# Cross attention on eight cores: transposes by row halves, loads in contiguous pieces on two queues, a tile's stages in another order, most value tiles copied by VectorE

## The chip, the cores and the metric

One Trainium2 chip, eight cores, one launch. Each core has TensorE (PE in the profile, its weight loads PEld), VectorE (DVE), ScalarE (ACT), GpSimd (POOL), SyncE (SP, here only a DMA queue), and 16 DMA engines. The metric is the device time of the slowest core in microseconds. The cores exchange nothing: core i computes 128 of the 1,024 rows of the output, from its own rows of x and the whole context of its batch.

## The reference

```python
x, ctx = (2, 512, 256), (2, 1024, 256)          # float32
wq, wk, wv = (256, 16 * 64); wo = (16 * 64, 256)
normed = x * rsqrt(mean(x ** 2, -1) + 1e-6) * norm_w
q, k, v = split_heads(normed @ wq), split_heads(ctx @ wk), split_heads(ctx @ wv)
attn = softmax(einsum("bhqd,bhkd->bhqk", q, k), axis=-1)      # no scale, 16 heads of 64
out = x + merge_heads(einsum("bhqk,bhkd->bhqd", attn, v)) @ wo
```

## The kernel before

A core holds Q = 128 query rows, KV = 1,024 keys, D = 256, 16 heads. Two heads make a **tile** of 128 columns of the projections; there are eight tiles, t = 0 to 7. Products whose inputs must keep float32 precision are made as three products of a high and a low part (`SPLIT`, `split_product`): ScalarE casts the high part (the `hi` copies), VectorE or GpSimd subtracts it from the original to give the low part (`lo`). The context comes in four quarters `c_raw[:, i]` of 256 keys, and each is split this way into `c_hl`.

The order of the work is written out by hand. `plan` (lines 129 to 150) is a list of named pieces, and every engine walks this one list and does its own share of each piece, in that order and with no reordering between them:

- `("c", i)`, `("wk", i)`, `("wv", g)`, `("wo", i)`: the split of a loaded piece. `("x",)`: the squares of x on ScalarE, the inverse root on GpSimd, the scaled x on VectorE. `("X",)`: its transpose on PE, and the scaling by norm_w on the way out.
- `("Q", g)`: queries of four tiles. `("K", t, h)`: keys of tile t, half h of the 1,024 keys, 12 matmuls of 512 columns a tile. ScalarE casts the high part of K from PSUM, VectorE makes the low part.
- `("V", ...)`: a unit of values, one PSUM bank. Values of column group g (256 columns = four heads) are needed by the value products of tiles 2g and 2g + 1. For groups 0 and 1 a unit here is one block of 128 keys by 512 columns; for groups 2 and 3 it is two blocks by 256 columns. ScalarE copies each unit to `v`.
- `("S", t)`: scores of both heads into PSUM tiles S[0] and S[1], head j in the row half j of the array. `("E", h)`: VectorE's maximum (it stands under "S"), ScalarE's exponential with its sum. `("N", h)`: VectorE's reciprocal and scaling.
- `("T", h, i)`: half i of a head's eight 128x128 transposes of the probabilities; a unit is one bank, and ScalarE copies it to `probs_T`, which has two buffers, by the tile's parity.
- `("PV", t)`: 16 value products, two heads in two column halves. ScalarE casts the high part of the context tile, VectorE makes the low part and so frees the bank. `("O",)`, `("OM",)`, `("OL",)`: output product of tiles 0 to 5, 6 and 7.

Four PSUM banks (`AUX`) go round among all units X, Q, K, V, T, PV and O in the order of the plan. A unit waits until the previous unit in its bank has been copied out (`before`, `freed`).

In the steady state a tile's **stage** on PE, counted from its scores, is S(t), PV(t-1), K(t+1), the transposes of head 2t, V, the transposes of head 2t+1, then the next S. The last two such stages have a second V unit ahead of K. The scores of a tile thus stand a whole stage ahead of its value product, with two buffers of `probs_T`.

All loads are issued by SP, in one queue, before anything else: wk 0, c 0, c 1, wv 0, wv 1, x, norm_w, c 2, c 3, wq 0, wk 1, wk 2, wv 2, wq 1, wk 3, wv 3, wo. A piece of wk, wv, wq or the context is, in DRAM, a strip of a wider row of each partition.

Of the kernel before, what the change touches and what calls it, by code (L numbers as in the profile page):

```python
# [7 lines left out]
def cross_attention_program(nc, x, nw_in, ctx_in, wq, wk, wv, wo, out):  # L8
# [19 lines left out]
    NT = wk.shape[1]  # L28
# [12 lines left out]
    with ctx:  # L41
# [3 lines left out]
        def sem(name):  # L45
# [3 lines left out]
        xres = sb("xres", [P, D], fp32)  # L49
        nw = sb("nw", [P, DC], fp32)  # L50
# [22 lines left out]
        probs_T = sb("probs_T", [P, 2, 2, KT, Q], fp32)  # L73
# [12 lines left out]
        ld_nw = sem("ld_nw")  # L86
# [21 lines left out]
        aux_free = [sem(f"aux_free{i}") for i in range(NA)]  # L108
# [19 lines left out]

        v_first = [("V", 0, WV_FIRST, k, 1) for k in range(KT)]
        v_rest = [("V", g, 1, k, 2) for g in range(WV_FIRST, VQ) for k in range(0, KT, 2)]  # L130
        plan = [("wk", 0), ("c", 0), ("c", 1), *(("wv", g) for g in range(WV_FIRST)), ("x",), ("c", 2), ("c", 3),
                ("K", 0, 0), v_first[0], ("X",), v_first[1], v_first[2], ("wk", 1), ("Q", 0), ("K", 0, 1), ("wk", 2),
                v_first[3], ("S", 0), ("E", 0), ("E", 1), ("N", 0), ("N", 1), v_first[4], v_first[5],
                ("wv", 2), ("K", 1, 0), ("K", 1, 1), v_first[6]]
        SPLITS = {1: [("wk", 3)], 2: [("wv", 3)], 4: [("wo", 0)], 5: [("wo", 1)]}
        Q1_SLOT = 2
        V_PER_SLOT = [0, 1, 1, 1, 1, 2, 2]
        for t in range(NT):
            T = [[("T", 2 * t + j, i) for i in range(KH)] for j in range(2)]
            K = [("K", t + 1, i) for i in range(KH)]  # L140
            scores = ("S", t + 1)
            softmax = [("E", 2 * t + 2), ("E", 2 * t + 3), ("N", 2 * t + 2), ("N", 2 * t + 3)]
            if t == 0:
                plan += [*T[0], v_first[7], *T[1], scores, *softmax]
            elif t < NT - 1:
                V = [v_rest.pop(0) for _ in range(V_PER_SLOT[t])]
                plan += [("PV", t - 1), *([("Q", 1)] if t == Q1_SLOT else []), *V[:-1], *K, *SPLITS.get(t, []),
                         *T[0], V[-1], *T[1], scores, *softmax]
            else:
                plan += [("PV", t - 1), ("O",), *T[0], *T[1], ("OM",), ("PV", t), ("OL",)]  # L150
# [6 lines left out]
        held = number("O")  # L157
        others = [(held + 1 + m) % NA for m in range(NA - 1)]
        BANKS = [n % NA if n <= held else others[(n - held - 1) % (NA - 1)] for n in range(len(UNITS))]

        def bank(n):
            return AUX[BANKS[n]]

# [16 lines left out]

        block = ctx.enter_context(nc.Block())

        @block.sync
        def _(sp):
            def load_c(i):
                sp.dma_start(c_raw[:, i], ctx_in[:, i]).then_inc(ld_c[i], 16)  # L186

            def load_wk(i):
                a, b = WK_GROUPS[i]
                sp.dma_start(wk_raw[:, a:b], wk[:, a:b]).then_inc(ld_wk[i], 16)  # L190

# [350 lines left out]
```

## Time and profile before

| | |
|---|---|
| median of 3 runs | 114.18 us (112.5 to 115.72) |
| the profiled execution | 113.26 us |
| its span, slowest core (5) | 111.5 us; the cores from 109.3 to 111.5 |
| PE busy | 102.0 us (91%) |
| PE weight loads busy | 87.3 us (78%) |
| VectorE busy | 52.9 us (47%) |
| ScalarE busy | 65.1 us (58%) |
| GpSimd busy | 13.3 us (12%) |
| loads from HBM | 5.37 MB, all within the first 23 us |

The span runs from the first to the last instruction of a core; the execution's time has a little more around it. PE's busy time is that of matmuls whose ends are modelled: a recorded matmul reaches past the start of the next. "Busy" of PEld counts time in which at least one weight load ran.

### The profile page before, as it was taken

Reading aid. Unit: us, or ns where it says so; the run is one execution under the profiler, and the core shown is the slowest. Engines: PE = TensorE matmul, PEld = TensorE weight load, DVE = VectorE, ACT = ScalarE, POOL = GpSimd, SP = SyncE. Lnnn points to the kernel's source line nnn. Section 1 sums busy time; section 2 is a strip of 40 time slices with the busy share of each in tenths; the row PEclk is TensorE's granted clock in tenths of the full one; section 3 lists DMA queues with packets and bytes.
Section 4 is the critical chain, followed back from the end, with each engine's and each line's share of the span. In section 5 each row is a group of like instructions: output and inputs, shape, how many; then the busy total and the mean of one; then the engine's idle time right before and its main releaser. Section 6 shows DMA issues by size and latency. Waiting matters only on the chain.

```text
span 111.5 us, 1971 instructions; the slowest of 8 cores (109.3 to 111.5 us)
## 1 busy us (share of the span) xinstructions
PE 102.0 (91%) x806; PEld 87.3 (78%) x806; DVE 52.9 (47%) x85; ACT 65.1 (58%) x123; POOL 13.3 (12%) x16
## 2 busy tenths in 40 slices
PE   4835499999999999999999999999999999999970
PEld 4724478968887789798978887897989798979960
DVE  0122770229540784388229807843862386238311
ACT  4133834365966379384847763793849384728610
POOL 2000300251130005100400000044004300000000
PEclk9996559999999999999999999999999999999999
DMA  2889999900000000000000000000000000000001
GB/s 62 112 129 295 329 272 345 376 15 0 0 0 0 0 0 6 0 3 0 3 6 0 0 0 6 0 0 0 0 6 0 0 0 0 0 6 0 0 0 47
DMA packets 2600, 5.62 MB, mean 50 GB/s; under 512 B 416, under 2 KB 928, under 8 KB 2464
## 3 DMA queue, kind: packets, MB, share of 16 engines
q1 hardware_dynamic: 2592, 5.51, 17.2%
q8 instruction: 6, 0.10, 0.4%
q14 instruction: 2, 0.02, 0.1%
HBM read 5.37 MB, written 0.13 MB: 49 GB/s over the span
## 4 chain that ended last, share of the span: by engine, by line
PE 86%; DMA 8%; DVE 1%; SPq 1%; issue 1%; ACT 1%
PE ps L398 41%; PE ps L495 14%; PE ps L484 13%; PE ps L473 11%; DMA wv_raw<-wv 8%; PE ps L432 3%; PE ps L407 3%; SPq L186 1%; DVE wv_hl L326 1%; ACT wv_hl L293 1%; PE ps L424 0%; DVE osb L389 0%; SPq L190 0%; DVE ctx_hl L326 0%; ACT ctx_hl L321 0%
## 5 line engine op out<-in xcount | busy, mean ns | idle before, releaser
L377 DVE TENSOR_REDUCE minus_max<-ps 128x1 f32<-128x1024 f32 x16 | 18.8, 1219 | 27.3 <-PE ps L473 27.3
L398 PE MATMUL ps<-wv_hl,c_hl 128*128 128x256 f32 (+1 forms) x144 | 27.5, 340 | 1.6 <-DVE wv_hl L326 1.6
L273 ACT ACTIVATE probs<-ps,minus_max 128x1024 f32<-128x1024 f32 x16 | 17.9, 1118 | 17.2 <-DVE minus_max L377 17.2
L398 PE MATMUL ps<-c_hl,wk_hl 128*128 128x512 f32 (+1 forms) x108 | 25.0, 381 | 3.1 <-DVE c_hl L326 3.1
L398 PEld LDWEIGHTS ps<-wv_hl,c_hl 128*128 128x128 f32 x144 | 21.7, 198 | 4.4 <-DVE wv_hl L326 1.8
L398 PEld LDWEIGHTS ps<-c_hl,wk_hl 128*128 128x128 f32 x108 | 18.9, 196 | 7.1 <-issue 2.8
L278 ACT COPY probs_T<-ps 128x512 f32<-128x512 f32 x32 | 17.2, 600 | 1.0 <-PE ps L484 1.0
L484 PE MATMUL ps<-ident,probs 128*128 128x128 f32 x128 | 16.5, 273 | 0.0
L495 PEld LDWEIGHTS ps<-probs_T,v 128*64 128x64 f32 x256 | 13.8, 137 | 2.7 <-issue 2.5
L495 PE MATMUL ps<-probs_T,v 128*64 128x128 f32 x256 | 15.8, 276 | 0.0
L484 PEld LDWEIGHTS ps<-ident,probs 128*128 128x128 f32 x128 | 14.6, 140 | 1.1
L326 DVE TENSOR_TENSOR k_hl<-ps,k_hl 128x512 fp32r<-128x512 f32 x16 | 11.0, 689 | 6.0 <-ACT k_hl L261 5.8
L261 ACT CAST k_hl<-ps 128x512 fp32r<-128x512 f32 x16 | 9.4, 591 | 7.2 <-PE ps L398 7.1
L473 PE MATMUL ps<-k_hl,q_hl 64*128 64x512 f32 x96 | 13.3, 408 | 0.0
L278 ACT COPY v<-ps 128x512 f32<-128x512 f32 x16 | 9.4, 592 | 6.7 <-PE ps L398 6.6
L345 DVE TENSOR_SCALAR probs<-probs,rec 128x1024 f32<-128x1024 f32 x16 | 12.1, 754 | 0.6
L473 PEld LDWEIGHTS ps<-k_hl,q_hl 64*128 64x128 f32 x96 | 8.4, 184 | 3.0 <-issue 1.5
L236 POOL TENSOR_TENSOR wo_hl<-wo_raw,wo_hl 128x1024 fp32r<-128x1024 f32 x2 | 4.8, 2386 | 27.1 <-ACT wo_hl L297 27.1
L236 POOL TENSOR_TENSOR wk_hl<-wk_raw,wk_hl 128x768 fp32r<-128x768 f32 (+1 forms) x3 | 4.4, 1465 | 21.2 <-ACT wk_hl L290 21.2
L414 PE MATMUL ps<-ident 128*128 128x128 f32 x16 | 3.8, 431 | 1.5 <-POOL ident L226 1.5
L283 ACT CAST c_hl<-c_raw 128x512 fp32r<-128x512 f32 x4 | 2.5, 618 | 4.3 <-DMA c_raw<-ctx 4.3
L414 PEld LDWEIGHTS ps<-ident 128*128 128x128 f32 x16 | 3.5, 330 | 1.5 <-POOL ident L226 1.5
(34 smaller groups left out, 47.3 us busy)
## 6 DMA issues: line engine op xcount, KB each, us to landing
c_raw<-ctx SPq DMA_DIRECT2D x4, 256.0 KB, 6.1
wv_raw<-wv SPq DMA_DIRECT2D x4, 256.0 KB, 8.5
wq_raw<-wq SPq DMA_DIRECT2D x2, 512.0 KB, 8.0
wo_raw<-wo SPq DMA_DIRECT2D x1, 1024.0 KB, 10.8
wk_raw<-wk SPq DMA_DIRECT2D x2, 384.0 KB, 8.7
wk_raw<-wk SPq DMA_DIRECT2D x2, 128.0 KB, 5.1
xres<-x SPq DMA_DIRECT2D x1, 128.0 KB, 8.4
out<-osb SPq DMA_DIRECT2D x1, 128.0 KB, 1.7
```

Of the source, the lines that this page charges most:

```text
L236: nc.gpsimd.tensor_tensor(dst, raw, hi.bitcast(fp32), ALU.subtract).then_inc(done, 1)
L261: nc.scalar.copy(k_hl[:, 0, t % 2, cols], bank(n)).then_inc(k_hi, 1)
L273: nc.scalar.activation(probs[:, h % 2], S[h % 2].rearrange("p b k -> p (b k)"), ACT.Exp, bias=minus_max[:, h:h + 1], accum_out=den[:, h:h ...
L278: nc.scalar.copy(dst, src).then_inc(aux_free[BANKS[n]], 1)
L326: return nc.vector.tensor_tensor(dst, raw, hi.bitcast(fp32), ALU.subtract)
L345: nc.vector.tensor_scalar(probs[:, h % 2], probs[:, h % 2], rec[:, h:h + 1], None, ALU.mult).then_inc(pn_ready, 1)
L377: nc.vector.tensor_reduce(minus_max[:, h:h + 1], S[h % 2].rearrange("p b k -> p (b k)"), AX.X, ALU.max, negate=True).then_inc(max_done, 1)
L398: last = mm(dst, lhs(l, c), rhs(r, c), start=(m == 0), stop=(m == len(terms) - 1))
L414: mm(AUX[NA - 1][:, 0:P], ident[:], ident[:], start=True, stop=True)
L473: last = mm(S[j][:, half], q_hl[rows(j), l, t], k_hl[rows(j), r, t % 2, BANK * half:BANK * half + BANK], start=(m == 0), stop=(m == len(SP ...
L484: last = nc.tensor.transpose(bank(n)[:, Q * m:Q * m + Q], probs[:, h % 2, P * k:P * k + P], ident[:])
L495: last = mm(bank(n)[rows(j), 0:Q], v[:, k, P * t + DK * j:P * t + DK * j + DK], probs_T[:, t % 2, j, k], start=(k == 0), stop=(k == KT - 1))
```

## The change

Six things are done at once.

1. **Transposes by row halves.** A 128x128 transpose becomes two, each of 64 query rows by 128 keys, out as 128x64: query rows 0 to 63 into one bank, 64 to 127 into another. A head thus fills both its banks together with its last transposes; unit `("T", h, 0)` issues nothing. `probs_T` has one buffer instead of two, and its copies wait for the value product of the tile before.
2. **Loads.** The host lays out each piece of wq, wk, wv and the context as one contiguous block; norm_w travels as two more columns of x. ScalarE's queue issues wk 0, wv 0 and x, behind its table load, SP's the rest, the four context quarters first.
3. **Order of a stage**: T, S, K, V, PV. Between the two exponentials of a tile stand the casts of the keys of the tile after.
4. **Values**: all units are two blocks of keys by 256 columns; those of groups 1 to 3 are copied by VectorE.
5. **The start**: one context quarter at a time, with a quarter of the keys (`KP`, `K`) and a value unit of that quarter. GpSimd now makes the low part of wv 1.
6. **The end**: S(7), O, PV(6), T(7), OM, PV(7), OL; the last head's transposes go to the banks of S[0]. One more warm-up product (9).

```diff
-        v_first = [("V", 0, WV_FIRST, k, 1) for k in range(KT)]
...
+        def scores(t):
+            return [("S", t), *E(2 * t), *K(t + 1), *E(2 * t + 1)]
...
+        plan = [("wk", 0), ("c", 0), ("KP", 0), ("wv", 0), *V(0, 0), ("c", 1), ("K", 0, 0), *V(0, 2), ("x",), ("c", 2),
+                ("KP", 1), *V(0, 4), ("c", 3), ("K", 0, 1), ("X",), ("Q", 0), ("wk", 1), *V(0, 6), ("wv", 1),
+                *scores(0), ("wk", 2), *V(1, 0, 2),
+                *T(0), *scores(1), ("wv", 2), *V(1, 4), ("PV", 0),
...
+                *T(5), *scores(6), *V(3, 4, 6), ("PV", 5),
+                *T(6), ("S", 7), *E(14), *E(15), ("O",), ("PV", 6), *T(7), ("OM",), ("PV", 7), ("OL",)]
...
+        last = number("T", NH - 1, 0)
+        BANKS = [n % NA for n in range(last)] + [NA, NA + 1, (last + 1) % NA]
...
+            nc.scalar.preload_act_table(ACT.Exp)
+            load_wk(act, 0)
+            load_wv(act, 0)
+            act.dma_start(x_and_nw[:], x_nw).then_inc(ld_x, 16)
...
-                    tiles = slice(KT // KH * half, KT // KH * (half + 1))
-                    evacuate(n, probs_T[:, t % 2, j, tiles], bank(n).rearrange("p (k q) -> p k q", q=Q))
+                    if t >= 1 and j == 0 and half == 0:
+                        act.wait_ge(*ready(number("PV", t - 1)))
+                    evacuate(n, probs_T[:, j, :, rows(half)], bank(n).rearrange("p (k q) -> p k q", q=DK))
...
+                if what == "V" and i[0] > 0:
+                    g, k = i
+                    n = number("V", g, k)
+                    dve.wait_ge(*ready(n))
+                    nc.vector.tensor_copy(v[:, k:k + 2, VW * g:VW * (g + 1)],
+                                          bank(n).rearrange("p (k m) -> p k m", k=2)).then_inc(aux_free[BANKS[n]], 1)
...
-                    for m in range(KT // KH):
-                        k = KT // KH * half + m
-                        last = nc.tensor.transpose(bank(n)[:, Q * m:Q * m + Q], probs[:, h % 2, P * k:P * k + P], ident[:])
-                    last.then_inc(aux_ready, 1)
+                    pe.wait_ge(pn_ready, h + 1)
+                    for k in range(KT):
+                        for q in range(2):
+                            last = nc.tensor.transpose(bank(n - 1 + q)[:, DK * k:DK * k + DK],
+                                                       probs[rows(q), h % 2, P * k:P * k + P], ident[rows(q), rows(q)])
+                            if k == KT - 1:
+                                last.then_inc(aux_ready, 1)
```

What the new plan does to the engines is seen in their instruction orders. First PE, two neighbouring stages in the middle of the program; L398 is `split_product` (keys and values), L484 the transposes, L473 the scores, L495 the value product. Before, stages 5 and 6:

```order
L473 MATMUL ps<-k_hl,q_hl 128x512 x12
L495 MATMUL ps<-probs_T,v 64x128 x16
L398 MATMUL ps<-wv_hl,c_hl 128x256 x12
L398 MATMUL ps<-c_hl,wk_hl 128x512 x12
L484 MATMUL ps<-ident,probs 128x128 x8
L398 MATMUL ps<-wv_hl,c_hl 128x256 x12
L484 MATMUL ps<-ident,probs 128x128 x8
L473 MATMUL ps<-k_hl,q_hl 128x512 x12
```

After (L408, L499, L486, L513 are the same four), two stages:

```order
L499 MATMUL ps<-ident,probs 128x64 x32
L486 MATMUL ps<-k_hl,q_hl 128x512 x12
L408 MATMUL ps<-c_hl,wk_hl 128x512 x12
L408 MATMUL ps<-wv_hl,c_hl 128x256 x24
L513 MATMUL ps<-probs_T,v 64x128 x16
L499 MATMUL ps<-ident,probs 128x64 x32
L486 MATMUL ps<-k_hl,q_hl 128x512 x12
L408 MATMUL ps<-c_hl,wk_hl 128x512 x12
L408 MATMUL ps<-wv_hl,c_hl 128x256 x24
L513 MATMUL ps<-probs_T,v 64x128 x16
```

The transposes of both heads moved together, in front of the scores; the value product moved from behind the scores to the end of the stage, right ahead of the next tile's transposes.

Second ScalarE at the start of the program, up to the first queries. Before:

```order
L290 ACT_TABLE_LOAD
L290 CAST wk_hl<-wk_raw 128x256
L283 CAST c_hl<-c_raw 128x512 x2
L293 CAST wv_hl<-wv_raw 128x512 x2
L286 ACTIVATE square,ssq<-xres 128x256
L283 CAST c_hl<-c_raw 128x512 x2
L261 CAST k_hl<-ps 128x512
L278 COPY v<-ps 128x512 x3
L290 CAST wk_hl<-wk_raw 128x256
L267 CAST q_hl<-ps 128x512
```

After:

```order
L295 CAST wk_hl<-wk_raw 128x256
L288 CAST c_hl<-c_raw 128x512
L298 CAST wv_hl<-wv_raw 128x512
L283 COPY v<-ps 128x2x256
L288 CAST c_hl<-c_raw 128x512
L266 CAST k_hl<-ps 128x512
L283 COPY v<-ps 128x2x256
L291 ACTIVATE square,ssq<-x_and_nw 128x256
L288 CAST c_hl<-c_raw 128x512
L283 COPY v<-ps 128x2x256
L288 CAST c_hl<-c_raw 128x512
L266 CAST k_hl<-ps 128x512
L272 CAST q_hl<-ps 128x512
```

The casts of the second, third and fourth context quarter (c_hl) each moved behind the copy of a value unit (v); before, all four stood ahead of every copy.

Third VectorE in one stage of the new program: the two maxima, the two scalings (L348) around the low parts of the keys, then the two value copies (L356), then the low part of the context tile.

```order
L387 TENSOR_REDUCE minus_max<-ps 128x1 x2
L346 RECIPROCAL rec<-den 128x1
L348 TENSOR_SCALAR probs<-probs,rec 128x1024
L329 TENSOR_TENSOR k_hl<-ps,k_hl 128x512 x2
L346 RECIPROCAL rec<-den 128x1
L348 TENSOR_SCALAR probs<-probs,rec 128x1024
L356 COPY v<-ps 128x2x256 x2
L329 TENSOR_TENSOR ctx_hl<-ps,ctx_hl 128x128
```

The value copies are new on this engine, and stand between the second scaling and the context tile's low part.

## Rows read from the trace of the kernel before

**Rows 1.** Cores, the slowest one's span and clock.
```profile
core 5: 111.5 us, clock 0.969
```

**Rows 2.** The page's shares of the chain that ended last, by engine.
```profile
PE 86%; DMA 8%; DVE 1%; SPq 1%; issue 1%; ACT 1%
```

**Rows 3.** Groups by shape on TensorE (PE) and its weight loads (PEld): busy, mean.
```profile
L484 PE MATMUL ps<-ident,probs 128*128 128x128 f32 x128 | 16.5, 273 | 0.0
L484 PEld LDWEIGHTS ps<-ident,probs 128*128 128x128 f32 x128 | 14.6, 140 | 1.1
L432 PEld LDWEIGHTS ps<-xnT,wq_raw 128*128 128x128 f32 x32 | 3.8, 191 | 0.3 <-issue 0.2
L473 PEld LDWEIGHTS ps<-k_hl,q_hl 64*128 64x128 f32 x96 | 8.4, 184 | 3.0 <-issue 1.5
```

**Rows 4.** Timeline, PE in tiles 3 to 7: start, length, engine, line, operation.
```profile
65.84 1.66 PE L473 MATMUL ps<-k_hl,q_hl 64*128 64x512 f32 x12
...
75.47 1.66 PE L473 MATMUL ps<-k_hl,q_hl 64*128 64x512 f32 x12
...
77.06 1.97 PE L495 MATMUL ps<-probs_T,v 128*64 128x128 f32 x32
...
78.96 1.69 PE L398 MATMUL ps<-wv_hl,c_hl 128*128 128x256 f32 x12
...
80.49 2.91 PE L398 MATMUL ps<-c_hl,wk_hl 128*128 128x512 f32 x12
...
83.24 1.03 PE L484 MATMUL ps<-ident,probs 128*128 128x128 f32 x8
...
97.56 1.66 PE L473 MATMUL ps<-k_hl,q_hl 64*128 64x512 f32 x12
```

**Rows 5.** Timeline, softmax of one tile on DVE and ACT.
```profile
67.53 2.36 DVE L377 TENSOR_REDUCE minus_max<-ps 128x1 f32<-128x1024 f32 x2 [3.48 <-PE ps L473]
...
68.79 1.12 ACT L273 ACTIVATE probs<-ps,minus_max 128x1024 f32<-128x1024 f32 x1 [2.16 <-DVE minus_max L377]
...
70.23 0.75 DVE L345 TENSOR_SCALAR probs<-probs,rec 128x1024 f32<-128x1024 f32 x1
```

**Rows 6.** Timeline, a value unit on PE and its copy on ACT.
```profile
30.58 1.52 PE L398 MATMUL ps<-wv_hl,c_hl 128*128 128x512 f32 x6
...
32.14 0.59 ACT L278 COPY v<-ps 128x512 f32<-128x512 f32 x1 [0.77 <-PE ps L398]
```

**Rows 7.** Timeline, the start up to the first scores.
```profile
7.96 0.62 ACT L283 CAST c_hl<-c_raw 128x512 fp32r<-128x512 f32 x1 [1.53 <-DMA c_raw<-ctx]
...
8.61 0.69 DVE L326 TENSOR_TENSOR c_hl<-c_raw,c_hl 128x512 fp32r<-128x512 f32 x1 [1.46 <-ACT c_hl L283]
...
11.61 0.41 ACT L286 ACTIVATE square<-xres 128x256 f32<-128x256 f32 x1
...
12.55 2.90 PE L398 MATMUL ps<-wv_hl,c_hl 128*128 128x512 f32 x6 [1.56 <-DVE wv_hl L326]
...
13.17 0.35 DVE L359 TENSOR_SCALAR xn<-xres,rstd 128x256 f32<-128x256 f32 x1 [0.73 <-POOL rstd L233]
...
15.91 0.61 DVE L368 TENSOR_SCALAR xnT<-ps,nw 128x128 f32<-128x128 f32 x2 [0.59 <-PE ps L424]
...
20.70 0.59 ACT L267 CAST q_hl<-ps 128x512 fp32r<-128x512 f32 x1 [0.89 <-PE ps L432]
...
21.32 0.69 DVE L326 TENSOR_TENSOR q_hl<-ps,q_hl 128x512 fp32r<-128x512 f32 x1 [4.79 <-ACT q_hl L267]
...
23.41 1.65 PE L473 MATMUL ps<-k_hl,q_hl 64*128 64x512 f32 x12
```

**Rows 8.** The page's slices, 2.79 us each: granted clock, then loads.
```profile
PEclk9996559999999999999999999999999999999999
...
GB/s 62 112 129 295 329 272 345 376 15 0 0 0 0 0 0 6 0 3 0 3 6 0 0 0 6 0 0 0 0 6 0 0 0 0 0 6 0 0 0 47
```

**Rows 9.** Timeline, the last product; before it PE waits for the last context tile.
```profile
108.23 0.62 PE L407 MATMUL ps<-wo_hl,ctx_hl 128*128 128x256 f32 x3 [0.68 <-DVE ctx_hl L326]
```

More of the change, by code:

```diff
@@ L135, in cross_attention_program, with V @@
[L135 to L150, printed above, removed]
+        def V(g, *tiles):
+            return [("V", g, k) for k in tiles]
@@ L409, in output, with keys @@
                 return last
+            def keys(t, h, first, quarters):
+                part = slice(first, first + quarters)
+                return split_product(bank(number("K", t, h)).rearrange("p (g k) -> p g k", k=KW)[:, part],
+                                     lambda l, c: wk_hl[:, l, t, c],
+                                     lambda r, c: c_hl[:, r, KQ // KH * h + part.start:KQ // KH * h + part.stop, c], DC)
             pe.wait_ge(const, 2)
@@ L434, in _ @@
                     last.then_inc(aux_ready, 1)
+                elif what == "KP":
+                    h = i[0]
+                    if before(number("K", 0, h)) is not None:
+                        pe.wait_ge(*freed(before(number("K", 0, h))))
+                    pe.wait_ge(wk_lo[0], 1)
+                    pe.wait_ge(c_lo, KQ // KH * h + 1)
+                    keys(0, h, 0, 1)
                 elif what == "K":
                     t, h = i
-                    if h == 0:
+                    if t == 0:
+                        pe.wait_ge(c_lo, KQ // KH * (h + 1))
+                        keys(0, h, 1, 1).then_inc(aux_ready, 1)
+                    else:
                         pe.wait_ge(wk_lo[group_of(WK_GROUPS, t)], 1)
-                    dst = bank(n).rearrange("p (g k) -> p g k", k=KW)
-                    per = KQ // KH
-                    for m in range(per if t == 0 else 1):
-                        if t == 0:
-                            pe.wait_ge(c_lo, per * h + m + 1)
-                            part = slice(m, m + 1)
-                        else:
-                            part = slice(0, per)
-                        last = split_product(dst[:, part], lambda l, c: wk_hl[:, l, t, c],
-                                             lambda r, c: c_hl[:, r, per * h + part.start:per * h + part.stop, c], DC)
-                    last.then_inc(aux_ready, 1)
+                        keys(t, h, 0, KQ // KH).then_inc(aux_ready, 1)
                 elif what == "V":
-                    g, groups, first, tiles = i
+                    g, first = i
                     if first == 0:
-                        for group in range(g, g + groups):
-                            pe.wait_ge(wv_lo[group], 1)
-                    for m in range(tiles):
+                        pe.wait_ge(wv_lo[g], 1)
+                    for m in range(2):
                         group, k = divmod(first + m, KW // P)
@@ L520, in by_columns, with by_groups @@
     def by_columns(w, width):
-        return np.ascontiguousarray(w.reshape(D // P, P, w.shape[1] // width, width).transpose(1, 2, 0, 3))
+        return np.ascontiguousarray(w.reshape(D // P, P, w.shape[1] // width, width).transpose(2, 1, 0, 3)).reshape(
+            w.shape[1] // width, P, D // P * width)
+    def by_groups(w, groups):
+        tiles = by_columns(w, P)
+        return np.concatenate([tiles[a:b].transpose(1, 0, 2).ravel() for a, b in groups])
+    BANK = 512
     shared = {
-        "norm_w": np.ascontiguousarray(nw.reshape(D // P, P).T),
-        "wq": by_columns(wq, P),
-        "wk": by_columns(wk, P),
+        "wq": by_groups(wq, [(i, i + BANK // ROWS) for i in range(0, INNER // P, BANK // ROWS)]).reshape(
+            INNER * ROWS // P // BANK, P, -1),
+        "wk": by_groups(wk, WK_GROUPS),
         "wv": by_columns(wv, VW),
```

135 lines of the change are left out of this document (64 added, 71 removed).

## The prediction

> **What bounds the kernel now.** I read the spans of the cores first, then the page's chain, then the groups by shape, then the timeline of one tile and of the start. The slowest core's span is 111.5 us [rows 1]; the profiled execution took 113.26 us, so 1.76 us lie around it. The chain is 86% TensorE, with 8% of DMA in front [rows 2]: from 12.55 us [rows 7] PE works without a gap of note. The reader is to see two stretches. Up to the first scores at 23.41 us [rows 7] the kernel waits for loads and for their splits; from there to the end (88.1 us) PE's own work is the time. A tile's stage is steady: scores to scores took 9.63 us with one value unit (65.84 to 75.47), and 11.05 us with two (97.56 less 75.47, two stages) [rows 4]. In a stage with two, PE has 1.59 us of scores, 1.90 of value product, two value units of 1.53, 2.75 of keys and two heads of transposes. A recorded PE piece ends some 0.16 us after the next one starts (78.96 + 1.69 against 80.49), so a head's eight transposes hold PE for 1.03 - 0.16 = 0.87 us [rows 4].
>
> **Transposes.** Before: 128 of 128x128, one head 0.87 us, 109 ns each. Now 16 per head, each 64 rows in and 64 columns streamed, two of them in different row halves and different banks. No row shows this form. From above: if nothing overlaps and each costs what a whole one does, 16 x 109 ns = 1.74 us a head. From below: two halves at once, and half the columns streamed, 8 x 55 ns = 0.44 us. Two rows speak for the low end. The score loads (64 rows, 128 columns) are 96 of 184 ns = 17.7 us of work in 8.4 us of busy time, so two run side by side; the transposes' loads are 128 x 140 = 17.9 us in 14.6, hardly so [rows 3]. And a transpose's load took 140 ns where the plain load of the same 128 columns in the same type took 191 [rows 3], so the load is not what sets 109 ns; the streamed columns are, and they halve. I take 0.45 us. The middle, 0.87, is two halves at once behind one load each at the old pace.
>
> The Trainium skill (TensorE: Matmul & The Clock Gate, section LDWEIGHTS (loading the stationary operand)) speaks against this part: a weight load costs its columns over 1.2, whatever the rows, so 107 ns for 128 columns, and halving the rows would leave a pair at that price, 0.87 us a head at best; the sum would then be rival A's. The trace half agrees: 140 against 191 ns puts the transposing load below that rule.
>
> **The stage in its new order**, counted from the start of scores S(t+1) at 0. S ends at 1.6. Keys 2.75, plus 0.15, my estimate for leaving the half-row shape: 4.5. Two value units: 7.5. Value product: 9.4. Then transposes of the next tile. Who releases them? DVE's two maxima start 1.69 after S began (67.53 less 65.84), the first exponential at 2.95, its scaled row is ready at 5.15 (70.23 + 0.75 less 65.84) [rows 4, 5]. Now ScalarE's two key casts (0.6 each) stand between the exponentials, so the second starts at 5.35, and its row is ready at 7.6; covered in every stage but the first. The value copies move from ScalarE to DVE behind it: 8.2 and 8.85. This takes 12 x 0.6 = 7 us off ScalarE and puts them on DVE; both have room, so it is worth nothing itself. But a new wait appears. A head now needs two of the four banks, and the second head's second bank is the value product's, free only after high and low part: in the trace 0.68 us after the product's recorded end [rows 9]. So the second head starts at 9.4 + 0.16 + 0.68 = 10.25 while the first is done at 9.85: 0.4 us idle. Stage: 10.7 us, against 11.05. With one value unit 7.9 + 0.84 + 0.45 = 9.2 against 9.63. With the second queries, 11.05. The first stage waits for two DVE copies (8.9) and takes 9.35. Sum from S(0) to S(7): 9.35 + 9.2 + 11.05 + 4 x 10.7 = 72.4, against 97.56 - 23.41 = 74.15: **gain 1.75 us**, where 14 heads x 0.42 = 5.9 us of PE work went away. (The value units of tiles 0 to 3 are 256 wide now, 1.53 instead of 1.36 to 1.42 us each; four of them lie here and are counted.)
>
> **The end.** Scores 7 at 0, ended 1.6, output product to 3.95, value product 6 to 5.85, first head 6.3, second 6.75. With a single buffer of transposed rows ScalarE starts its four copies at 6.5 and ends them at 8.7; the last value product, begun at once before, starts then. It ends at 10.8; before it ended at 108.23 - 0.68 - 97.56 = 10.0 [rows 4, 9]: **loss 0.8 us**.
>
> **The start.** Order on PE: keys quarter, values, keys quarter, values, each needing its own piece of the context, and on ScalarE the copy of each value unit now stands before the cast of the next piece. So PE cannot go on until its own last unit is copied. From recorded end to copy 0.04 (30.58 + 1.52 against 32.14) [rows 6], plus 0.16; copy 0.54 to 0.59; cast to low part 0.65 and low part 0.69 [rows 7]; 0.06 to PE: a gap of 2.14 us, twice. In the third the square stands between, and DVE takes the scaled x before the low part: from the square to the end of that 13.17 + 0.35 - 11.61 = 1.9, so 3.3 us. Chain from the first value unit: 1.5, gap 2.14, keys and values 2.27, gap 3.3, 2.27, gap 2.14, keys 0.77, x transposes and scaling 1.3, queries 1.75, cast and low part with 0.2 before them 1.57 (20.70, 21.32 and 23.41 show its parts) [rows 7] = 19.1 us. Before, the same work from 12.55 to 23.41 took 10.9 us, cold clock and one quarter of keys less apart.
>
> When does it begin? It needs the first quarter of the context, the first keys' and values' weights, while the other queue brings the second quarter: 0.9 MB. At core 5's pace (62, 112, 129, 295 GB/s in slices of 2.79 us) [rows 8] they are in at 8.6, split by 10.0. At the later slices' 330 GB/s from the second slice on they are in at 5.0, split by 6.4. The two queues share the same engines; contiguous pieces and the 1 KB list of scales gone (one issue less, no tiny packets) may help. I take 9.0, nearer the row. Then the clock: after the gaps of the start it fell towards half (1.2 instead of 2.4 GHz) in the slices from 8.4 to 19.5 us, and six value matmuls took 2.90 us instead of 1.52 [rows 6 to 8]. The chain holds 6.8 us of PE work between gaps as long; all cold is +6.8, none 0; I take 1.4, since its bursts are longer than before. First scores: 9.0 + 19.1 + 1.4 = 29.5, against 23.41: **loss 6.1 us**.
>
> **Sum.** 111.5 + 6.1 - 1.75 + 0.8 = 116.65, plus 1.76: 118.4 us. The median of before, 114.18, is 0.9 above its profiled run; I add nothing for that, so the ends lean up.
>
> **Rivals.**
> A, the pair of halves keeps 109 ns: for it the load rule above, against it the 140 ns. The heads then cover the bank wait: stages 9.8, 9.6, 11.5, 4 x 11.15 = 75.5, end 0.9 worse: from S(0) on 90.4 instead of 88.1. 29.5 + 90.4 + 1.76 = 121.7 us.
> B, the loads held the start and now come early (6.4), clock full: first scores 25.5, 112.65, 114.4 us: no change that can be told. For it: 112 and 129 GB/s in the second and third slice, against 376 later [rows 8], leave room. Against: the 19.1 us do not hang on loads.
> C, faster: the bank wait and the late copies do not bite, because the value product's two parts are done within the first head, and PE keeps its whole 5.9 + 0.8 us: 81.4 from S(0) on. With S(0) at 27.7 this is 110.9 us. It decides as soon as S(0) lies under 28.7. Against it: 0.68 us in rows 9 is longer than a head.
> D, the halves' loads run one after the other: 1.74 us a head, some 12 us over A, 134 us; against it the overlapping score loads.
>
> **How the numbers follow.** Forecast 0.50, A 0.17, B 0.16, C 0.12, D 0.05. A change of under 2% (111.9 to 116.5 us) cannot be told from none. Faster: C, 0.12. Same: B and the forecast's low edge with early loads, 0.24. Slower: 0.64. The range leaves out C, D and the coldest start: 112.8 to 123.0.
>
> **What would show it.** Right: first scores near 29 us on the slowest core, three PE gaps of 2 to 3.5 us before them, ended by the low part of the context; transposes x16 recorded near 0.6 us; 0.3 to 0.5 us of PE idle in the middle of each tile's transposes; 2 us before the last value product, ended by ScalarE. Wrong: gaps under 1 us in the start, transposes of a head at 0.87 or more, stages under 10.3 us.

## The result and the profile after

The changed kernel took 125.23 us (median of 4 runs, 124.41 to 132.15), the kernel before 113.8 in the same sessions. The run of 132.15 us fell into a slower state of the chip, in which the cores of one die had a lower clock, and the ratios here and below leave such runs out. The ratio is 1.1076, with a 95% interval of 1.0996 to 1.1157: 11% slower. The forecast was slower, at 118.4 us and no more than 123.0. It was wrong in size, and the measured time lies outside its range.

Spans and granted clocks of two cores of the changed kernel, the slowest and one of the fastest:

```profile
core 6: 122.6 us, clock 0.884
core 7: 119.5 us, clock 0.943
```

Against [rows 1] the slowest span grew from 111.5 to 122.6 us, 11.1 us. The mean granted clock fell from 0.969 to 0.884. The page's chain, and its slices (3.07 us each here) of granted clock and of loads:

```profile
PEclk9995555555569999999999999999999999999998
...
GB/s 48 261 254 325 354 332 179 0 0 0 5 0 0 0 0 5 0 0 0 8 3 0 0 5 0 0 0 5 0 0 0 5 0 0 5 0 0 0 5 43
...
PE 75%; issue 16%; ACT 3%; DVE 2%; POOL 1%; POOLq 0%; DVEq 0%; ACTq 0%
```

The loads are faster than before: 261 and 254 GB/s in the second and third slice, where [rows 8] had 112 and 129. But the granted clock is at half in eight slices, the fourth to the eleventh, where before it was at half in two and close to it in a third [rows 8], and "issue" is 16% of the chain: PE stood still in the start. (The chain counts the time from 1.5 to 18.3 us as one wait for nothing that it can name; the timeline below says what PE waited for.)

The timeline of PE in the start of the changed kernel (start, length, engine, line, operation, and in brackets the idle time before and who ended it). L408 is keys and values, L439 the transposes of x, L447 the queries, L486 the scores:

```profile
6.49 0.95 PE L408 MATMUL ps<-c_hl,wk_hl 128*128 128x256 f32 x6 [0.88 <-DVE c_hl L329]
8.44 2.67 PE L408 MATMUL ps<-wv_hl,c_hl 128*128 128x256 f32 x12 [1.01 <-DVE wv_hl L329]
13.03 1.65 PE L408 MATMUL ps<-c_hl,wk_hl 128*128 128x256 f32 x6 [1.92 <-DVE c_hl L329]
14.48 2.76 PE L408 MATMUL ps<-wv_hl,c_hl 128*128 128x256 f32 x12
20.40 1.62 PE L408 MATMUL ps<-c_hl,wk_hl 128*128 128x256 f32 x6 [3.16 <-DVE c_hl L329]
21.82 2.76 PE L408 MATMUL ps<-wv_hl,c_hl 128*128 128x256 f32 x12
26.59 1.62 PE L408 MATMUL ps<-c_hl,wk_hl 128*128 128x256 f32 x6 [2.01 <-DVE c_hl L329]
28.01 0.63 PE L439 MATMUL ps<-ident,xn 128*128 128x128 f32 x2
30.22 3.75 PE L447 MATMUL ps<-xnT,wq_raw 128*128 128x128 f32 x16 [1.58 <-DVE xnT L378]
33.62 2.76 PE L408 MATMUL ps<-wv_hl,c_hl 128*128 128x256 f32 x12
36.31 1.66 PE L486 MATMUL ps<-k_hl,q_hl 64*128 64x512 f32 x12
```

The first scores start at 36.31 us; before it was 23.41 [rows 7]. Four gaps (1.92, 3.16, 2.01, 1.58 us) stand in it. And every piece between them is slow: 12 value matmuls of 256 columns hold PE for 2.6 us and more, against 1.53 in the steady stages [rows 4].

What a gap is made of is seen on ScalarE and VectorE, first gap, same kernel:

```profile
11.15 0.59 ACT L283 COPY v<-ps 128x512 f32<-128x512 f32 x1 [3.49 <-PE ps L408]
11.63 0.62 ACT L288 CAST c_hl<-c_raw 128x512 fp32r<-128x512 f32 x1
12.28 0.69 DVE L329 TENSOR_TENSOR c_hl<-c_raw,c_hl 128x512 fp32r<-128x512 f32 x1 [3.90 <-ACT c_hl L288]
```

The value unit that began at 8.44 ends at 11.11. ScalarE copies it from 11.15, and only then casts the second context quarter (11.63), VectorE makes its low part (12.28), PE goes on at 13.03. No piece of this chain is a load: the cast started when ScalarE's own copy before it was done.

From the first scores on, the changed kernel is faster. A stage with two value units, on PE (with the second and the eighth scores around it) and on VectorE:

```profile
45.46 1.67 PE L486 MATMUL ps<-k_hl,q_hl 64*128 64x512 f32 x12
...
65.58 1.66 PE L486 MATMUL ps<-k_hl,q_hl 64*128 64x512 f32 x12
67.17 3.01 PE L408 MATMUL ps<-c_hl,wk_hl 128*128 128x512 f32 x12
70.02 3.03 PE L408 MATMUL ps<-wv_hl,c_hl 128*128 128x256 f32 x24
72.98 1.97 PE L513 MATMUL ps<-probs_T,v 128*64 128x128 f32 x32
74.88 1.52 PE L499 MATMUL ps<-ident,probs 64*128 64x64 f32 x32
76.18 1.66 PE L486 MATMUL ps<-k_hl,q_hl 64*128 64x512 f32 x12
...
107.98 1.66 PE L486 MATMUL ps<-k_hl,q_hl 64*128 64x512 f32 x12
```

```profile
75.30 0.29 DVE L329 TENSOR_TENSOR ctx_hl<-ps,ctx_hl 128x128 fp32r<-128x128 f32 x1 [1.20 <-ACT ctx_hl L324]
```

Scores to scores are 10.60 us (65.58 to 76.18) where they were 11.05 [rows 4]. The first scores to the eighth's (107.98) take 71.67 us where they took 74.15. The last stretch, from the eighth scores, takes 14.6 instead of 13.9 us. The balance of the slowest core is thus: start +12.9, stages -2.5, end +0.7, together 11.1 us.

### The profile page after: what moved, and what is told of

It reads as the page before. It is cut to its first block, busy times and chain, and to the rows that moved or that the text cites. A ratio compares the mean times of both kernels' runs of the same rounds, so it can differ in the third digit from the quotient of the medians.

```text
span 122.6 us, 2340 instructions; the slowest of 8 cores (119.5 to 122.6 us)
## 1 busy us (share of the span) xinstructions
PE 105.4 (86%) x984; PEld 92.7 (76%) x984; DVE 59.2 (48%) x96; ACT 59.2 (48%) x111; POOL 15.0 (12%) x17
## 4 chain that ended last, share of the span: by engine, by line
PE 75%; issue 16%; ACT 3%; DVE 2%; POOL 1%; POOLq 0%; DVEq 0%; ACTq 0%
PE ps L408 38%; PE ps L513 12%; PE ps L486 10%; PE ps L499 8%; PE ps L447 5%; PE ps L417 2%; ACT probs_T L283 2%; DVE c_hl L329 1%; DVE xnT L378 0%; ACT k_hl L266 0%; ACT v L283 0%; POOL rstd L233 0%; ACT c_hl L288 0%; DVE osb L399 0%; DVE xn L369 0%
## 5 line engine op out<-in xcount | busy, mean ns | idle before, releaser
L408 PE MATMUL ps<-c_hl,wk_hl 128*128 128x512 f32 (+1 forms) x108 | 27.0, 401 | 8.0 <-DVE c_hl L329 8.0
L408 PEld LDWEIGHTS ps<-c_hl,wk_hl 128*128 128x128 f32 x108 | 20.1, 210 | 14.4 <-issue 8.2
L408 PE MATMUL ps<-wv_hl,c_hl 128*128 128x256 f32 x192 | 29.4, 315 | 1.0 <-DVE wv_hl L329 1.0
L408 PEld LDWEIGHTS ps<-wv_hl,c_hl 128*128 128x128 f32 x192 | 28.5, 224 | 1.7 <-DVE wv_hl L329 1.2
L513 PE MATMUL ps<-probs_T,v 128*64 128x128 f32 x256 | 16.1, 276 | 0.8 <-ACT probs_T L283 0.8
L513 PEld LDWEIGHTS ps<-probs_T,v 128*64 128x64 f32 x256 | 14.0, 137 | 2.1 <-ACT probs_T L283 0.8
L486 PE MATMUL ps<-k_hl,q_hl 64*128 64x512 f32 x96 | 13.3, 404 | 0.0
L348 DVE TENSOR_SCALAR probs<-probs,rec 128x1024 f32<-128x1024 f32 x16 | 12.1, 754 | 0.6
L499 PE MATMUL ps<-ident,probs 64*128 64x64 f32 x256 | 11.2, 227 | 1.1 <-issue 0.5
L499 PEld LDWEIGHTS ps<-ident,probs 64*128 64x128 f32 x256 | 9.3, 139 | 3.2 <-issue 2.4
L486 PEld LDWEIGHTS ps<-k_hl,q_hl 64*128 64x128 f32 x96 | 9.4, 186 | 0.8
L324 ACT CAST ctx_hl<-ps 128x128 fp32r<-128x128 f32 x8 | 2.1, 267 | 16.1 <-PE ps L513 16.1
L283 ACT COPY v<-ps 128x512 f32<-128x512 f32 x4 | 2.3, 586 | 12.8 <-PE ps L408 12.8
L356 DVE COPY v<-ps 128x512 f32<-128x512 f32 x12 | 7.8, 681 | 0.0
L329 DVE TENSOR_TENSOR ctx_hl<-ps,ctx_hl 128x128 fp32r<-128x128 f32 x8 | 2.3, 292 | 10.9 <-ACT ctx_hl L324 10.9
L329 DVE TENSOR_TENSOR c_hl<-c_raw,c_hl 128x512 fp32r<-128x512 f32 x4 | 2.8, 690 | 9.5 <-ACT c_hl L288 9.4
## 6 DMA issues: line engine op xcount, KB each, us to landing
wk_raw<-wk SPq DMA_DIRECT2D x2, 384.0 KB, 10.6
```

Source lines behind the costliest of these rows:

```text
L283: nc.scalar.copy(dst, src).then_inc(aux_free[BANKS[n]], 1)
L329: return nc.vector.tensor_tensor(dst, raw, hi.bitcast(fp32), ALU.subtract)
L348: nc.vector.tensor_scalar(probs[:, h % 2], probs[:, h % 2], rec[:, h:h + 1], None, ALU.mult).then_inc(pn_ready, 1)
L356: nc.vector.tensor_copy(v[:, k:k + 2, VW * g:VW * (g + 1)], bank(n).rearrange("p (k m) -> p k m", k=2)).then_inc(aux_free[BANKS[n]], 1)
L408: last = mm(dst, lhs(l, c), rhs(r, c), start=(m == 0), stop=(m == len(terms) - 1))
L486: last = mm(S[j][:, half], q_hl[rows(j), l, t], k_hl[rows(j), r, t % 2, BANK * half:BANK * half + BANK], start=(m == 0), stop=(m == len(SP ...
```

## The experiments

Eleven kernels were run, each against the kernel before in the same session. Times are medians; ratios are to the kernel before.

**1. The casts ahead of the copies.** One line of the plan of the changed kernel; nothing is computed otherwise.

```diff
-        plan = [("wk", 0), ("c", 0), ("KP", 0), ("wv", 0), *V(0, 0), ("c", 1), ("K", 0, 0), *V(0, 2), ("x",), ("c", 2),
-                ("KP", 1), *V(0, 4), ("c", 3), ("K", 0, 1), ("X",), ("Q", 0), ("wk", 1), *V(0, 6), ("wv", 1),
+        plan = [("wk", 0), ("c", 0), ("KP", 0), ("wv", 0), ("c", 1), ("x",), *V(0, 0), ("c", 2), ("K", 0, 0), ("c", 3),
+                *V(0, 2), ("KP", 1), *V(0, 4), ("K", 0, 1), ("X",), ("Q", 0), ("wk", 1), *V(0, 6), ("wv", 1),
```

> The changed kernel with one edit: in the plan each context quarter's split, and x's squares, stand ahead of the copy of a value unit instead of behind it. Theory (the copies in front of the casts made the gaps, and the gaps took the clock away): the three PE gaps of 1.9, 3.2 and 2.0 us before the first scores vanish, the clock is back at full before them, first scores at 21 to 24 us instead of 36.3, time 109 to 113 us. Rival (the loads land too late anyway, the gaps are theirs): the gaps stay, 124 to 126 us. Rival (the clock falls for another reason and stays at half up to the scores): gaps gone but matmuls at half pace, first scores 27 to 30, 115 to 119 us.

It took 112.22 us, ratio 0.9898 (0.9819 to 0.9977): 13 us less than the changed kernel, from four pieces of the plan moved forward. PE on its slowest core:

```profile
9.59 2.82 PE L408 MATMUL ps<-wv_hl,c_hl 128*128 128x256 f32 x12 [2.69 <-DVE wv_hl L329]
12.21 1.30 PE L408 MATMUL ps<-c_hl,wk_hl 128*128 128x256 f32 x6
13.35 1.60 PE L408 MATMUL ps<-wv_hl,c_hl 128*128 128x256 f32 x12
...
17.67 0.38 PE L439 MATMUL ps<-ident,xn 128*128 128x128 f32 x2
19.84 3.63 PE L447 MATMUL ps<-xnT,wq_raw 128*128 128x128 f32 x16 [1.79 <-DVE xnT L378]
23.12 1.80 PE L408 MATMUL ps<-wv_hl,c_hl 128*128 128x256 f32 x12
```

The three gaps before the context quarters are gone on this core; the one before the queries stays (1.79 us, for the scaling of x's transposes). The first value unit still ran cold, that is at half clock, at 2.6 us, the next ones at 1.4 to 1.5. So the loads were in time, the copies ahead of the casts were the cause, and with the gaps gone the clock was back at full from 13.35 us on. It did not stay there on the two slowest cores: behind the gap of 1.79 us the queries of this core held PE for 3.28 us at a granted clock of 0.52, against 1.70 in the kernel before. The first scores came at 21.3 to 24.9 us over the eight cores, the last of them beyond the 24 expected. On another core a gap of 0.64 us remained, where the third quarter's split was late.

**2. The clock alone.** The gaps of the changed kernel are left, and filled with products that nobody reads.

```diff
+            FILLERS = {("KP", 0): 5, ("V", 0, 0): 10, ("V", 0, 2): 15, ("V", 0, 4): 10, ("X",): 4}
...
+                for _ in range(FILLERS.get((what, *i), 0)):
+                    mm(S[1][:, 1, 0:P], ident[:], ident[:], start=True, stop=True)
```

> The changed kernel with products of the identity into an unused bank put on PE into the gaps of the start (5, 10, 15, 10 and 4 of them, 0.21 us each at full clock); all waits stay. Theory (8.8 of the 27.9 us between first value unit and first scores are the halved clock, the other 19.1 the chain of waits): granted clock near 1 in the start, first scores at 27.5 to 29.5 us, time 115.5 to 118.5 us. Rival (the clock isn't held by work in the gaps, or the gaps alone cost it all): 124 us or more, since the fillers then take 0.43 us each.

It took 117.94 us, ratio 1.0379 (1.0275 to 1.0483), 7.3 us less than without the fillers, though PE has more to do. The granted clocks were 0.993 to 1.000 on all cores. PE in the start, fillers at L525:

```profile
8.72 1.69 PE L408 MATMUL ps<-wv_hl,c_hl 128*128 128x256 f32 x12 [0.89 <-DVE wv_hl L329]
10.25 2.39 PE L525 MATMUL ps<-ident 128*128 128x128 f32 x20
12.39 0.96 PE L408 MATMUL ps<-c_hl,wk_hl 128*128 128x256 f32 x6
...
14.63 3.51 PE L525 MATMUL ps<-ident 128*128 128x128 f32 x30
...
25.30 2.02 PE L449 MATMUL ps<-xnT,wq_raw 128*128 128x128 f32 x16 [0.90 <-DVE xnT L378]
...
28.73 1.66 PE L488 MATMUL ps<-k_hl,q_hl 64*128 64x512 f32 x12
```

The value unit at 8.72 holds PE for 1.5 us, not 2.6. The first scores start at 28.73: 20.0 us after the first value unit, where the changed kernel took 27.87. That is the chain of waits with the clock at full, 0.9 us over my sum of 19.1. The 0.9 us lie between x's transposes and the queries, 2.17 us (23.13 to 25.30) where I had put 1.3: VectorE makes the low part of the keys, 0.69 us, before it scales the transposed x, and I had left that out. On the slowest core the start is 12.9 us longer than before although its first value unit came 4.1 us sooner (8.44 against 12.55): from there on it took 17.0 us more. 7.9 of these are the halved clock, and the rest are the waits, with some 0.8 for one quarter of the keys more. Every core lost to the clock: from the first value unit to the first scores the eight cores took 24.8 to 27.9 us in the changed kernel, and 20.0 on all eight with the gaps filled.

**3. Whole transposes in the new order.**

```diff
...
-                    for k in range(KT):
-                        for q in range(2):
-                            last = nc.tensor.transpose(bank(n - 1 + q)[:, DK * k:DK * k + DK],
-                                                       probs[rows(q), h % 2, P * k:P * k + P], ident[rows(q), rows(q)])
+                    for m in range(KT // KH):
+                        k = KT // KH * half + m
+                        last = nc.tensor.transpose(bank(n)[:, Q * m:Q * m + Q], probs[:, h % 2, P * k:P * k + P], ident[:])
...
```

(The copies to `probs_T` go by halves of the keys, to match.)

> The changed kernel with the transposes whole again, 8 of 128x128 a head, in the new order and with one buffer of transposed rows. Theory (two halves run at once, 62 ns a pair against 109 ns a whole one, of which the bank wait gives half back): stages with two value units 11.0 to 11.15 us instead of 10.6, 3 to 4.5 us slower than the changed kernel, 128 to 130 us. Rival (the saving is all swallowed by the wait for the value product's bank): within 1 us of the changed kernel.

It took 127.72 us, ratio 1.126 (1.1142 to 1.1378), 2.5 us over the changed kernel: less than the 3 to 4.5 expected. The stage is 11.20 us from scores to scores, a little over the 11.0 to 11.15 expected:

```profile
66.04 1.65 PE L487 MATMUL ps<-k_hl,q_hl 64*128 64x512 f32 x12
...
73.44 1.97 PE L510 MATMUL ps<-probs_T,v 128*64 128x128 f32 x32
75.34 1.97 PE L498 MATMUL ps<-ident,probs 128*128 128x128 f32 x16
77.24 1.65 PE L487 MATMUL ps<-k_hl,q_hl 64*128 64x512 f32 x12
```

The seven stages take 75.2 us against 71.7 of the changed kernel, 3.6 more. 0.7 of it came back in the start, where the scores began at 35.59 instead of 36.31: with such gaps the clock of the start differs from run to run. In a kernel whose start has no such gaps the same edit can be told better; that is experiment 9.

The transposes of the changed kernel by shape, PE and its weight loads:

```profile
L499 PE MATMUL ps<-ident,probs 64*128 64x64 f32 x256 | 11.2, 227 | 1.1 <-issue 0.5
```

```profile
L499 PEld LDWEIGHTS ps<-ident,probs 64*128 64x128 f32 x256 | 9.3, 139 | 3.2 <-issue 2.4 <-DVE v L356 0.6
```

256 loads of 139 ns are 35.6 us of work in 9.3 us of busy time: the loads of both halves run together, and reach over those of the next pair. The recorded piece at 74.88 holds 32 matmuls in 1.30 us up to the scores, the wait for the bank included. Single records of it start in pairs, 62 ns apart. The Trainium skill's rule for a weight load (TensorE: Matmul & The Clock Gate, section LDWEIGHTS (loading the stationary operand)), 128 columns in 107 ns whatever the rows, is not the price of these loads: a pair of them is through every 62 ns, matmuls included. The measurement decides. The 140 ns that the forecast held against the rule does not speak against it, as it is itself more than 107.

**4. The value copies back on ScalarE.**

```diff
-                elif what == "V" and i[0] == 0:
+                elif what == "V":
```

(and VectorE's branch for them taken out).

> The changed kernel with all value units copied by ScalarE again. Theory (both engines have room, the copies' place is worth little): stages as they are, only the first, which waits for two VectorE copies before its second head, loses 0.5 us or so of its wait: 0 to 1 us faster, 124 to 125.5 us. Rival (VectorE's relief of ScalarE is what holds the stages at 10.6): stages of 11 us and more, 3 us slower or worse.

It took 124.11 us, ratio 1.0926 (1.0821 to 1.1031), 1.1 us under the changed kernel, but the two intervals overlap. What the traces show is the first stage: in experiment 8's kernel, which has the same edit, it took 8.71 instead of 9.15 us, and on core 0 of this kernel 8.67 instead of 9.11. The next stage did not move (30.34 to 39.50 there, 9.16 us, and 45.46 to 54.63, 9.17, in the changed kernel). The seven stages together took 71.2 to 71.3 us over the eight cores here, 71.7 to 71.8 in the changed kernel. VectorE's copies buy nothing; in the first stage, where two of them stand before the second head's banks, they cost 0.4 us. The rest of the 1.1 us is not shown to be an effect of the edit.

**5. Two buffers of transposed rows.**

```diff
-        probs_T = sb("probs_T", [P, 2, KT, Q], fp32)
+        probs_T = sb("probs_T", [P, 2, 2, KT, Q], fp32)
...
-                    if t >= 1 and j == 0 and half == 0:
-                        act.wait_ge(*ready(number("PV", t - 1)))
+                    if t >= 2 and j == 0 and half == 0:
+                        act.wait_ge(*ready(number("PV", t - 2)))
```

> The changed kernel with two buffers of transposed rows again, by the tile's parity. My forecast put the 0.8 us of the end down to the single buffer. If that is so, the last value product starts 1 us sooner and the time is 123.8 to 124.5 us. Rival (the four copies are late because the last transposes are, buffers or not): no difference beyond 0.5 us from the changed kernel, 124.5 to 125.8 us, the gap before the last value product as it was.

It took 124.18 us, ratio 1.0945 (1.0874 to 1.1015). By the time alone that would be my theory's range, but its interval overlaps that of the changed kernel, and the trace says no. The end of this kernel, and under it ScalarE in the changed kernel:

```profile
115.05 0.62 PE L417 MATMUL ps<-wo_hl,ctx_hl 128*128 128x256 f32 x3
115.92 0.40 PE L513 MATMUL ps<-probs_T,v 128*64 128x128 f32 x2 [0.25 <-ACT probs_T L283]
116.90 1.93 PE L513 MATMUL ps<-probs_T,v 128*64 128x128 f32 x30 [0.58 <-ACT probs_T L283]
```

```profile
114.59 2.05 ACT L283 COPY probs_T<-ps 128x512 f32<-128x512 f32 x4 [0.42 <-PE ps L499]
```

The last value product starts in earnest 1.85 us after the output product that stands before it, as in the changed kernel (114.93 to 116.79, 1.86). The four copies take ScalarE 2.05 us and begin when the first head is transposed; the buffer has no part in it. My reason for the 0.8 us was wrong, and that the amount came out near was luck.

**6 and 7. The loads, in the kernel before.** First the contiguous pieces alone.

```diff
-                sp.dma_start(c_raw[:, i], ctx_in[:, i]).then_inc(ld_c[i], 16)
+                sp.dma_start(c_raw[:, i].rearrange("p c k -> p (c k)"), ctx_in[i]).then_inc(ld_c[i], 16)
```

(wk, wv and wq likewise, with the host's layout of the change.)

> The kernel before with one part of the change: wk, wv, wq and the context as contiguous blocks in DRAM; same order, one queue, norm_w still its own load. Theory (the contiguous pieces are what doubled the early rate, 261 instead of 112 GB/s in the second slice): first value unit on PE at 9.5 to 10.5 us instead of 12.55, time 111.5 to 112.7 us, 1 to 2% faster than before. Rival (the second queue or the end of the 1 KB load of scales did it): slices as before, 113 to 114.5 us.

111.41 us, ratio 0.9825 (0.9769 to 0.9881), a touch more gain than expected. Then norm_w in x's load alone:

```diff
-            sp.dma_start(xres[:], x).then_inc(ld_x, 16)
-            with nc.allow_non_contiguous_dma(reason="256 scales, two on each partition"):
-                sp.dma_start(nw[:], nw_in).then_inc(ld_nw, 16)
+            sp.dma_start(x_and_nw[:], x_nw).then_inc(ld_x, 16)
```

> The kernel before with another part alone: norm_w as two more columns of x, pieces in their old strips. Theory (contiguity is what speeds the loads): c 2 and c 3 are issued 2.8 us earlier, but first value unit within 0.7 us of before, time 113 to 114.5 us. Rival (the 2.79 us issue and the packets of 8 bytes held the loads): early slices over 200 GB/s, first value unit before 10.5 us, 111.5 to 112.7 us.

114.01 us, ratio 1.0089 (1.004 to 1.0137): no gain, if anything 0.9% worse, for which I have no reason. The slices of loads of the two kernels, 2.7 to 2.8 us each, contiguous pieces first:

```profile
GB/s 67 197 265 318 297 371 328 119 0 0 0 0 0 0 6 0 0 3 0 3 6 0 0 0 6 0 0 0 0 6 0 0 0 0 0 6 0 0 0 48
```

```profile
GB/s 71 139 191 232 368 383 298 208 35 0 0 0 0 0 0 6 0 3 0 3 6 0 0 0 6 0 0 0 0 0 6 0 0 0 0 6 0 0 0 47
```

The second slice has 197 and 139 GB/s, against 112 [rows 8]; the third 265 and 191 against 129. These are the slowest cores. Over all eight cores the second slice had 67 to 112 GB/s before, 70 to 205 with norm_w in x's load, and 174 to 228 with contiguous pieces; the third does not tell them apart (129 to 355 before, 207 to 316 contiguous). With contiguous pieces the first value unit starts at 9.5 to 10.6 us over the eight cores, before at 10.6 to 12.55, and with norm_w in x's load at 11.0 to 12.8. This is the part of the loads' change that pays. It is not a matter of packets: the trace counts 2,600 of them, 5.62 MB, in both kernels. The Trainium skill (DMA: Bandwidth & Descriptors, section Specifications) asks for transfers of 512 bytes or more for full rate; a quarter of the context is 2 KB to a partition both in strips and in one block, above that in both, and the second slice's rates still differ.

**8. A mended kernel.** The changed kernel with the casts ahead of the copies, all value copies on ScalarE, x's transposes before the third value unit and the queries behind it, and the two copies of the last head on VectorE beside ScalarE's two.

```diff
+        plan = [("wk", 0), ("c", 0), ("KP", 0), ("wv", 0), ("c", 1), ("x",), *V(0, 0), ("c", 2), ("K", 0, 0), ("c", 3),
+                *V(0, 2), ("X",), *V(0, 4), ("Q", 0), ("KP", 1), ("K", 0, 1), ("wk", 1), *V(0, 6), ("wv", 1),
...
+                if what == "T" and i[0] == NH - 1:
+                    n = number("T", *i)
+                    dve.wait_ge(*ready(n))
+                    nc.vector.tensor_copy(probs_T[:, 1, :, rows(i[1])], bank(n).rearrange("p (k q) -> p k q", q=DK)).then_inc(
+                        aux_free[BANKS[n]], 1)
```

> The changed kernel with the casts ahead of the copies, all value copies on ScalarE, x's transposes and the queries drawn ahead of the last keys of tile 0, and the last head's two copies on VectorE. By my sums from the traces: 112.2 (casts ahead), 1.1 less for the value copies, 1.5 to 1.9 less for the gap before the queries, 1.0 less at the end: 107.5 to 109.5 us. If the gaps only move elsewhere: 110.5 to 112.

109.07 us, ratio 0.9645 (0.9549 to 0.974). PE on its slowest core:

```profile
21.63 1.67 PE L485 MATMUL ps<-k_hl,q_hl 64*128 64x512 f32 x12
...
30.34 1.66 PE L485 MATMUL ps<-k_hl,q_hl 64*128 64x512 f32 x12
...
39.50 1.67 PE L485 MATMUL ps<-k_hl,q_hl 64*128 64x512 f32 x12
...
99.89 0.62 PE L416 MATMUL ps<-wo_hl,ctx_hl 128*128 128x256 f32 x3
...
101.43 1.93 PE L512 MATMUL ps<-probs_T,v 128*64 128x128 f32 x30 [0.26 <-DVE probs_T L355]
```

The first scores start at 21.63 us, 1.8 earlier than before the change. The last value product waits to 101.43, 1.54 after the output product, not 1.86: a gain of 0.3 us, less than the 1.0 that I had put on it.

**9. The same with whole transposes.**

> The same mended kernel without the fillers, but with whole 128x128 transposes. Theory (the halves save 0.6 us a stage, as between the changed kernel and the one with whole transposes there, 10.60 against 11.20): 3.5 to 5 us slower than 109.1, 112.5 to 114 us, about the time of the kernel before. Rival (in this order the halves' gain hangs on something else in the changed kernel): within 2 us of 109.1.

The edit is that of experiment 3. 113.25 us, ratio 1.0002 (0.9946 to 1.0058), 4.2 us over the mended kernel, and its stages are again 11.20 us. With the start mended the row halves are worth 4 us: the whole lead of the mended kernel over the kernel before. The new order of a stage brings nothing of its own: with whole transposes its seven stages take 75.3 us, where the kernel before took 74.15.

**10. Loads of the change, one queue, in the kernel before.** Both edits of 6 and 7 together.

> The kernel before with contiguous pieces and norm_w in x's load together, one queue. The contiguous pieces alone gave 1.7 us, norm_w's place alone nothing. If they add up: 111 to 111.8 us. If the 2.8 us of issue time had been hidden only by slow strips, and now hold c 2 and c 3 and wq: 110 to 110.9 us.

111.3 us, ratio 0.9845 (0.9749 to 0.994): the contiguous pieces' gain and no more. The second queue was not tried by itself, so its part in the changed kernel's early loads stays open.

**11. Fillers in the mended kernel.**

```diff
-    WARM_UP = 9
+    WARM_UP = 12
...
+                if (what, *i) == ("KP", 0):
+                    for _ in range(8):
+                        mm(S[1][:, 1, 0:P], ident[:], ident[:], start=True, stop=True)
```

> The mended kernel of the run before (casts ahead, value copies on ScalarE, x's transposes and queries early, last head's copies on VectorE) with 12 instead of 9 warm-up products and 8 products of the identity on PE behind the first keys quarter, in the time in which it waits for wv 0. There the slowest core ran its first value unit and a keys quarter at half clock: 2.72 and 1.14 us instead of 1.5 and 0.75. If the fillers keep the clock up and end before wv 0 is split: 1 to 1.8 us faster, 107.3 to 108.3 us. If they stand in the way on cores whose loads land early, or the clock falls all the same: 108.7 to 110 us.

107.23 us, ratio 0.9485 (0.941 to 0.956), a little better than expected and the fastest of all: 5% under the kernel before, 14% under the changed one. PE in its start, fillers at L523:

```profile
7.89 1.95 PE L523 MATMUL ps<-ident 128*128 128x128 f32 x16
9.59 1.68 PE L407 MATMUL ps<-wv_hl,c_hl 128*128 128x256 f32 x12
...
19.82 1.67 PE L485 MATMUL ps<-k_hl,q_hl 64*128 64x512 f32 x12
```

The first value unit now takes 1.5 us on the slowest core instead of 2.7, and the spans of all cores lie within 104.3 and 105.6 us. The intervals of this ratio and of experiment 8's just touch; the traces part the two kernels, with 10.2 us from the first value unit to the first scores on seven of the eight cores (11.1 on the other) against 11.5 to 12.8.

## Why the prediction was wrong, step by step

- **The loads** (0.9 MB in, first value unit at 9.0 us). It came at 8.44 on the slowest core, 0.6 us sooner.
- **The chain of waits in the start** (19.1 us at full clock, gaps of 2.14, 3.3 and 2.14). The gaps were recorded as 1.92, 3.16 and 2.01, each 0.13 to 0.22 less than the step's, since a recorded matmul reaches 0.16 us past the next start. They are right, and experiment 1 shows that the order of copies and casts made them. With the clock at full the chain was 20.0 us: the terms listed add up to 19.0, and the one for x's transposes and scaling, 1.3 us, was 2.17, for want of VectorE's low part of the keys.
- **The clock in the start** ("all cold is +6.8, none 0; I take 1.4"). This is the step that failed. The term was 7.9 us on the slowest core, 27.87 less 20.0. The mechanism was named, its size was not. I chose near the low end because the bursts of PE work are longer than in the kernel before; but bursts of 2 to 4.2 us between gaps of 1.6 to 3.2 us did not bring the clock back on the slowest core in some 25 us. And the upper bound was too low: it counted the PE work between the gaps, where 5.2 us were lost, and left out what stands behind them and ran cold too, the queries (3.40 us, 1.78 with the gaps filled) and the last value unit (2.69, against 1.65). On core 7, where the clock came back for parts of the start, the first scores started at 33.12 us and the term was still 4.7 us, the least of the eight. So the slowest of eight cores explains some 3 us of the miss; 1.4 us was too little for any of them. The row that the term was read from was also read too wide: the low clock stood in the slices from 8.4 to 16.7 us [rows 8], not to 19.5.
- **Row halves** (0.45 us a head). Eight pairs of 62 ns, 0.50 us. Right within a tenth, and A and D fall with it: a pair is not 109 ns, nor are the loads one after the other.
- **The wait for the bank** (0.4 us in each stage). The second head started at 75.66, 0.07 after VectorE's low part (75.30 + 0.29), and the first had been issued by 75.43, so 0.23 us were lost, not 0.4, the first head being 0.05 longer and the low part 0.1 sooner.
- **The stages** (10.7, 9.2, 11.05, first 9.35; sum 72.4). They were 10.60, 9.17, 10.95 and 9.15; sum 71.67. None is off by more than 0.2 us, the sum by 1%.
- **The end** (0.8 us lost, by the single buffer). 0.7 us lost; the cause given was wrong (experiment 5), so the near amount is luck. The four copies stand behind transposes that now come last, and the last product waits for them; two of them moved to VectorE (experiment 8) gave back 0.3 us.
- **The rivals.** B (the start held by loads) needed first scores at 25.5 us, and experiment 1 refutes it: the same loads, with the casts moved, gave no such gaps on the slowest core. C needed the first scores under 28.7 us, and they were not; its other half, that the wait for the bank vanishes, did not come either.
- **The sum** was 116.65 us for the span. With 7.9 instead of 1.4 for the clock, 20.0 instead of 19.1 for the chain, and the other terms as forecast, it would have been 124.05; less the 0.6 us of the first value unit, 0.7 of the stages and 0.1 of the end it is the 122.6 measured. The range ended at 123.0 because it left out the coldest start, which was the one that came.

The loss lies in the start alone: 4.1 us gained up to the first value unit, then 17.0 lost, of which 7.9 were not waiting but working at half speed.

## What to carry to other kernels

Where engines walk one common list, look at what each piece makes every engine do: a copy that frees a buffer, put ahead of a cast that feeds the next product, turns a pipeline into a chain. Price a gap on TensorE twice, once for its length and once for the clock that it may take from all the work behind it, up to the next long stretch without gaps, and for every core, the worst above all; where a gap can't be closed, fill it with products that nobody reads. Before judging a large change as a whole, take its parts alone: here row halves (4 us) and contiguous loads (2 us) were good, and an order in the start, worth 13 us, hid them.

## What the runs showed of the hardware that I had not expected

- The granted clock stayed at half (1.2 GHz) from the fourth to the eleventh slice, some 25 us, though PE worked in bursts of 2 to 4.2 us between the gaps; with the gaps filled the mean over the whole span was 0.993 to 1.000 on every core of the same kernel.
- Two 64-row transposes in different row halves go through in 62 ns, 57% of a whole one (109 ns), loads of both included.
- Loads of the same bytes in pieces of the same 2 KB to a partition reached 174 to 228 GB/s in the second slice when each piece was one block in DRAM, and 67 to 112 in strips, with eight cores reading at once, in one profiled execution of each kernel (experiments 6 and 7). In the third slice the ranges overlap.
- DMA issues of ScalarE's queue ran while its table load was still under way: they stand at 0.75 to 2.1 us in the changed kernel's trace, the table load at 0.71 to 1.99.
